# A transformer layer on one core: a new order of loads, banks and copies at its beginning

## The chip, the cores and the metric

The kernel runs on one core of one Trainium2 chip. The metric is the device time of one execution, in microseconds. The core has five engines with their own instruction streams: TensorE (PE, with its weight loads PEld), VectorE (DVE), ScalarE (ACT), GpSimd (POOL) and SyncE (SP). SP, ACT and POOL issue DMAs. Engines wait for one another and for DMAs through semaphores.

## The reference

One layer: attention with a latent key and value of 64 numbers a token, residual and layer norm, then a feed-forward net with weights quantised to four bits, residual and layer norm. There are 16 batches of 256 tokens of 256 channels.

```python
k_eff = (Wdq.T @ Wuq.T @ Wuk).reshape(nh, hs, Lkv)
v_eff = (Wuv.T @ Wo.T).reshape(Lkv, nh, hs).transpose(1, 0, 2)
c_kv = x @ Wdkv.T
q = (x @ Wdq.T @ Wuq.T).reshape(B, T, nh, hs).transpose(0, 2, 1, 3)
q_lat = jnp.einsum('bhtd,hdl->bhtl', q, k_eff)
scores = jnp.einsum('bhtl,bsl->bhts', q_lat, c_kv) / jnp.sqrt(jnp.float32(hs))
...
attn = jax.nn.softmax(scores, axis=-1)
ctx = jnp.einsum('bhts,bsl->bhtl', attn, c_kv)
y = jnp.einsum('bhtl,hld->bhtd', ctx, v_eff)
...
x = _layernorm(x + attention(x))
x = _layernorm(x + gelu(x @ quantised(up_kernel) + up_bias) @ quantised(down_kernel) + down_bias)
```

## The kernel before

There are two parts. The first does attention for the 16 batches, with the quantising of one slice of the feed-forward weights per batch beside it; the second does the feed-forward net in eight units of 512 tokens. The change touches the beginning of the first part only.

**Order of work.** Every engine has a stream that is written out by hand as a `step(i, s)`. In step s an engine does pieces of up to five batches: `now` is batch s, `nxt` is s+1, `far` is s+2, `farther` is s+3, `old` is s-1. A step has twelve slots u. Steps -3 to 3 are unrolled, so that conditions such as `s == -2` hold at the beginning alone. A stream is executed strictly in order, and so a waiting instruction holds back all that stands behind it on its engine.

**A batch's way.** `x_transposes` puts x^T of a batch into a bank of PSUM (TensorE, PROJ[0], which is bank 4). `save_xT` copies it to SBUF (ScalarE). `down_projection` multiplies it by Wdq and Wdkv into PROJ[1] (bank 5); the result is called cc. `save_cc` rounds it into cc2 (ScalarE), and `cc_low_part` takes the rest (VectorE). Two DMAs of SP, the stacking of cc, put that rest on other partitions of cc2 and count `cc_stacked`. `projection` makes q into PROJ[1] and k into PROJ[0]. ScalarE, VectorE and GpSimd split q and k into three bf16 parts (hi, mid, lo), and twelve DMAs of 128 KB copy the parts into rows of `q_stk` and `k_stk` (`stk_loaded`). For batch 0 five of the twelve are issued by ScalarE (`stack_k`), the others by SP. `first_scores` multiplies the stacks; VectorE takes maxima (`maxima`), a row of which goes back through `nmT` and a DMA into `q_stk`, and `second_scores` gives what ScalarE exponentiates.

**The start.** Weights are loaded, transposed and multiplied with one another (the fold: wuqT, woT, foldT, then `wq2`, `wv2`, `wk2`). TensorE does this fold, x^T and cc of batch 0, and waits until the whole fold is done (`fold_sb` 9, `fold_high` 5) before step -2. Step -2 does q and k of batch 0 and x^T and cc of batch 1. Step -1 does the first scores of batch 0 in its slots, q and k of batch 1 in slots 1 and 2, and ends in slot 11; step 0 begins with the first scores of batch 1. POOL makes masks, an identity and constant rows (`thr_q`, `thr_k`), and six DMAs of POOL copy these rows into the three buffers of the stacks.

Of the kernel before, what the change touches and what calls it, by code (L numbers as in the profile page):

```python
# [28 lines left out]
P = 128  # L29
# [16 lines left out]
def mk_layer(nc, x, Wdq, Wuq, Wdkv, Wuk, Wuv, Wo, up_w, up_b, dn_w, dn_b, out):  # L46
# [37 lines left out]
    with ExitStack() as top:  # L84
# [23 lines left out]
        ffn_loaded = sem("ffn_loaded")  # L108
        const_made = sem("const_made")
        rows_set = sem("rows_set")  # L110
        thr_made, thr_set = sem("thr_made"), sem("thr_set")
# [64 lines left out]
        with ExitStack() as pa:  # L176
# [64 lines left out]

            def per_block(t):
                return t[:].unsqueeze(2).to_broadcast([P, 256 // BLK, BLK])

            with nc.Block() as block:

                @block.sync
                def _(sp):
# [14 lines left out]
                    def step(i, s):  # L263

                        if live(i, s + 3) and not (i is None and s + 3 < 2):
# [14 lines left out]
                        if live(i, s + 2):  # L280
# [25 lines left out]
                        if i is None and s == -3:  # L306
                            sp.dma_start(w_raw[:, 0:CC * F], up_w.rearrange("(c p) f -> p c f", p=P)).then_inc(ffn_loaded, 16)
# [10 lines left out]
                def _(pe):  # L318
# [72 lines left out]
                    def x_transposes(b):  # L391
                        pe.wait_ge(x_loaded[b.m], (b.round + 1) * 16)
                        if b.after(1):
                            pe.wait_ge(k_rest, b.n)
                        for c in range(CC):
                            for t in range(TB):
                                last = nc.tensor.transpose(PROJ[0][:, c * T + t * P:c * T + (t + 1) * P],
# [3 lines left out]
                    def down_projection(b):  # L401
# [3 lines left out]
                        elif b.after(1):  # L405
                            pe.wait_ge(q_rest, b.n)
                        for c in range(CC):
                            last = mm(PROJ[1][:, 0:T], wdT[:, c, :], xT[:, c, :], start=c == 0, stop=c == CC - 1)
                        last.then_inc(cc_ready, 1)

                    def projection(b, w, which, ps, ready):

                        pe.wait_ge(cc_stacked[b.m], (b.round + 1) * 32)
                        if ps is PROJ[0] and b.after(4):
# [59 lines left out]
                    def step(i, s):  # L474
                        old, now, nxt, far, farther = (Batch(i, s + k) for k in (-1, 0, 1, 2, 3))
                        has_old, has_now, has_nxt, has_far, has_farther = (live(i, s + k) for k in (-1, 0, 1, 2, 3))
                        for u in range(U):
# [19 lines left out]
                            if u == 1 and has_far:  # L497
                                projection(far, wq2, 0, PROJ[1], q_ready)
# [45 lines left out]
                    pe.wait_ge(fold_sb, 3)  # L544
# [5 lines left out]
                    pe.wait_ge(fold_sb, 4)  # L550
# [3 lines left out]
                    pe.wait_ge(fold_sb, 9)  # L554
                    pe.wait_ge(fold_high, 5)
# [5 lines left out]
                def _(act):  # L561
# [3 lines left out]
                    def stack_k(b):  # L565

                        for part, done in enumerate((k_hi, k_mid)):
                            act.wait_ge(done, b.n + 1)
                            for r in range(NPROD):
                                if K_PARTS[r] == part:  # L570
                                    act.dma_start(
# [761 lines left out]
```

## Time and profile before

| | |
|---|---|
| median of 3 runs | 466.54 us (464.39 to 470.07) |
| the profiled execution | 464.81 us, its span 463.1 us |
| PE, DVE, ACT, POOL busy | 400.0, 373.0, 295.4, 165.4 us |
| first scores of batch 0 begin | 29.5 us |
| first scores of batch 1 begin | 45.7 us |

Busy time counts instructions of an engine; an idle engine counts only where another waits for it. The profiled execution has 1.7 us between its span and its time.

### The profile page before, as it was taken

The page shows a single profiled execution, that of the slowest core. Times are in us where ns is not written, and L with a number is a line of the kernel's source. Part 1 is how long each engine was busy: PE and PEld are TensorE (multiplying, and loading weights), DVE is VectorE, ACT ScalarE, POOL GpSimd, SP SyncE. Part 2 cuts the span into 40 slices and gives each one's busy share as a digit, 9 for nine tenths or more (in the row PEclk, how much of TensorE's full clock was granted, in tenths as well). Part 3 has the DMA queues.
Part 4 walks back from the last instruction along what each step waited for, and adds up shares of the span by engine and source line. Part 5 has one row for each costly group of instructions (what it writes and reads, how often), then busy time and mean ns, then how long its engine had stood idle before and what let it go on. Part 6 is the DMA issues. An engine that isn't in the chain of part 4 may idle for free. (4 is left out here: it accounts for less than half of the span.)

```text
span 463.1 us, 13482 instructions
## 1 busy us (share of the span) xinstructions
PE 400.0 (86%) x4917; PEld 314.6 (68%) x4917; DVE 373.0 (81%) x888; ACT 295.4 (64%) x535; POOL 165.4 (36%) x308
## 2 busy tenths in 40 slices
PE   6348989999999988998999989858999999999980
PEld 4226667776776766676676667436999888888870
DVE  3217889999999999999999998677656886786776
ACT  2213667787786777777678665645777666667650
POOL 8101214333432433333333241234007347347451
PEclk9657899999999999999999998886999999999995
DMA  6695545554545554554454450000000100110112
GB/s 114 147 245 149 147 136 159 140 145 117 159 131 136 140 156 121 142 139 129 128 149 140 108 137 26 4 2 1 1 1 0 47 27 21 45 45 0 47 45 92
DMA packets 47014, 44.25 MB, mean 96 GB/s; under 512 B 5378, under 2 KB 46602, under 8 KB 46960
## 3 DMA queue, kind: packets, MB, share of 16 engines
q1 hardware_dynamic: 45952, 42.42, 32.7%
q0 software_dynamic: 288, 0.42, 1.2%
q10 hardware_dynamic: 720, 0.66, 0.6%
q8 instruction: 37, 0.61, 0.6%
q14 instruction: 17, 0.14, 0.1%
HBM read 11.21 MB, written 4.19 MB: 33 GB/s over the span
## 5 line engine op out<-in xcount | busy, mean ns | idle before, releaser
L583 ACT ACTIVATE p<-bank 128x512 f32<-128x512 f32 x192 | 111.1, 603 | 60.1 <-PE bank L320 59.9
L805 DVE TENSOR_REDUCE nmax<-bank 128x4 f32<-128x512 f32 x192 | 129.1, 680 | 13.3 <-PE bank L320 11.7
L320 PE MATMUL bank<-k_stk,q_stk 103*128 103x128 bf16 x768 | 77.1, 225 | 4.8 <-DVE nmax L805 2.8
L320 PE MATMUL bank<-q_stk,k_stk 106*128 106x128 bf16 x768 | 75.1, 221 | 3.0 <-DMA q_stk<-nmT 3.0
L320 PE MATMUL bank<-p,v_sb 128*32 128x256 f32 (+1 forms) x1024 | 69.3, 343 | 0.1
L1239 DVE TENSOR_TENSOR h_lo<-h_f,h_hi 128x512 fp32r<-128x512 f32 x64 | 52.9, 835 | 19.9 <-ACT h_hi L1136 19.8
L1128 ACT ACTIVATE h_f<-bank,up_bias 128x512 f32<-128x512 f32 x64 | 44.1, 688 | 38.2 <-PE bank L1091 36.3
L1101 PE MATMUL bank<-w_q,h_hi 128*128 128x256 f32 x256 | 65.9, 291 | 0.7 <-DVE h_lo L1239 0.5
L1101 PE MATMUL bank<-w_q,h_lo 128*128 128x256 f32 x256 | 63.9, 280 | 0.0
L320 PEld LDWEIGHTS bank<-k_stk,q_stk 103*128 103x128 bf16 x768 | 46.6, 99 | 20.6 <-DVE nmax L805 5.1
L320 PEld LDWEIGHTS bank<-q_stk,k_stk 106*128 106x128 bf16 x768 | 51.4, 99 | 5.8 <-DMA q_stk<-nmT 3.6
L1091 PE MATMUL bank<-x1T_hi,w_q 128*128 128x512 f32 x128 | 51.5, 402 | 1.5 <-DVE x1T_lo L1234 1.5
L1101 PEld LDWEIGHTS bank<-w_q,h_hi 128*128 128x128 f32 x256 | 48.1, 188 | 6.3 <-DVE h_lo L1239 3.0
L745 POOL TENSOR_TENSOR q_part<-q_r,q_part 128x512 bf16<-128x512 f32 x16 | 18.6, 1161 | 93.3 <-ACT q_part L631 93.3
L1091 PE MATMUL bank<-x1T_lo,w_q 128*128 128x512 f32 x128 | 51.3, 401 | 0.0
L1101 PEld LDWEIGHTS bank<-w_q,h_lo 128*128 128x128 f32 x256 | 48.2, 188 | 1.9
L320 PE MATMUL bank<-mask_qk,ident_bf 128*32 128x128 bf16 x512 | 31.1, 226 | 13.0 <-DVE nmax L805 12.9
L1136 ACT ACTIVATE h_hi<-h_f 128x512 fp32r<-128x512 f32 x64 | 40.5, 633 | 2.0
L751 POOL TENSOR_TENSOR resid<-yn,xr 128x256 f32 (+1 forms) x32 | 23.2, 728 | 46.2 <-DVE yn L858 46.2
L320 PEld LDWEIGHTS bank<-p,v_sb 128*32 128x32 f32 x1024 | 20.4, 108 | 20.7 <-ACT p L583 6.5
L320 PEld LDWEIGHTS bank<-mask_qk,ident_bf 128*32 128x32 bf16 x512 | 14.3, 96 | 29.0 <-DVE nmax L805 22.3
L320 PE MATMUL bank<-mask_kq,ident_bf 128*32 128x128 bf16 x512 | 30.6, 222 | 0.1
(147 smaller groups left out, 719.3 us busy)
## 6 DMA issues: line engine op xcount, KB each, us to landing
q_stk<-q_part SPq DMA_DIRECT2D x96, 128.0 KB, 2.4
k_stk<-k_part SPq DMA_DIRECT2D x91, 128.0 KB, 2.4
x_in<-in_L_attn_x_dram SPq DMA_DIRECT2D x16, 256.0 KB, 3.5
xr<-in_L_attn_x_dram SPq DMA_DIRECT2D x16, 256.0 KB, 3.5
out_dram<-y SPq DMA_DIRECT2D x8, 512.0 KB, 3.0
cc<-cc_low SPq DMA_DIRECT2D x32, 64.0 KB, 2.0
w_raw<-in_L_ffn_up_kernel_dram SPq DMA_DIRECT2D x1, 1024.0 KB, 6.2
w_raw<-n_L_ffn_down_kernel_dram SPq DMA_DIRECT2D x1, 1024.0 KB, 7.5
```

What stands on the lines that cost most here:

```text
L320: return nc.tensor.matmul(o, lhsT, rhs, start=start, stop=stop, **kw)
L583: nc.scalar.activation(dst, PS2[u % 2][:, :].rearrange("p (h q) -> p h q", h=G), ACT.Exp, scale=SCALE).then_inc(exp_done, 1)
L745: pool.tensor_tensor(part[:, :, :], rest[:, :, :], mid[:, :, :], ALU.subtract).then_inc(done, 1)
L751: pool.tensor_tensor(resid[:, bass.ds(b.n * TB + t, 1), :], yn[:, t:t + 1, :], xr[b.m][:, t:t + 1, :], ALU.add).then_inc(resid_done, 1)
L805: nc.vector.tensor_reduce(nmax[:, u % 3, h0:h0 + G], PS1[u % 2][:, :].rearrange("p (h k) -> p h k", h=G), axis=AX_X, op=ALU.max, negate=Tr ...
L1091: last = nc.tensor.matmul(UP[f % 2][:, :], wq_up[:, c, f * P:(f + 1) * P], part[b.m][:, c, :], start=k == 0, stop=k == 3)
L1101: last = nc.tensor.matmul(DN[t][:, 0:C], part[f % 4][:, t * P:(t + 1) * P], wq_dn[:, f, :], start=f == 0 and part is h_hi, stop=f == FC - ...
L1128: nc.scalar.activation(h_f[f % 4][:], UP[f % 2][:, :], ACT.Gelu_apprx_tanh, bias=up_bias[:, f:f + 1]).then_inc(h_done, 1)
L1136: nc.scalar.activation(h_hi[f % 4][:], h_f[f % 4][:], ACT.Copy).then_inc(h_hi_done, 1)
L1239: nc.vector.tensor_tensor(h_lo[f % 4][:], h_f[f % 4][:], h_hi[f % 4][:].bitcast(F32), ALU.subtract).then_inc(h_lo_done, 1)
```

## The change

On VectorE the rest of batch 0's cc and the second part of wq2 move ahead of two copies of the fold. On TensorE the wait for the whole fold is split: q of batch 0 waits for wq2 alone, k of batch 0 for the rest. x^T and cc of batch 1 go to banks 3 and 2, and no longer wait for q and k of batch 0 to leave banks 4 and 5; ScalarE then saves x^T of batch 1 in slot 2, and its cc in slot 4, ahead of `stack_k`, which keeps three of its five DMAs (the two of k's mid part go to SP). ScalarE issues the loads of Wuq, Wuk and Wuv at the very start; the x of batches 1 and 2 are loaded early by SP. POOL copies the constant rows of the first stack at once, before it makes the masks, and those of the other two when cc of batch 0 is stacked. The load of the up weights moves from step -3 to step -2, behind the stacking of cc of batch 1; the load of the down weights and bias from step -2 to step 0.

```diff
@@ SP @@
                     sp.dma_start(x_in[0][:], x_v[:, 0:TB, :]).then_inc(x_loaded[0], 16)
-                    sp.dma_start(wuq2[:, :, 0:L], Wuq.rearrange("(c p) l -> p c l", p=P)).then_inc(wuq_loaded, 16)
                     sp.dma_start(wo, Wo.rearrange("(c p) m -> p c m", p=P)).then_inc(wo_loaded, 16)
-                    sp.dma_start(wuk2[:, :, 0:L], Wuk.rearrange("(c p) l -> p c l", p=P)).then_inc(wuk_loaded, 16)
-                    sp.dma_start(wuv2[:, :, 0:L], Wuv.rearrange("(c p) l -> p c l", p=P)).then_inc(wuv_loaded, 16)
+                    sp.dma_start(x_in[1][:], x_v[:, TB:2 * TB, :]).then_inc(x_loaded[1], 16)
                     sp.dma_start(up_b_rows[:], up_b.rearrange("(f p) -> f p", p=P)).then_inc(up_b_loaded, 16)
-                    sp.dma_start(x_in[1][:], x_v[:, TB:2 * TB, :]).then_inc(x_loaded[1], 16)
+                    sp.dma_start(x_in[2][:], x_v[:, 2 * TB:3 * TB, :]).then_inc(x_loaded[2], 16)
...
-                                    if stk is k_stk and part < 2 and i is None and s == -2:
+                                    if stk is k_stk and part < 1 and i is None and s == -2:
...
-                        if i is None and s == -2:
-                            sp.dma_start(w_raw[:, CC * F:], dn_w.rearrange("(f p) c -> p f c", p=P)).then_inc(ffn_loaded, 16)
-                            sp.dma_start(dn_bias[:], dn_b.partition_broadcast(P)).then_inc(ffn_loaded, 16)
...
-                        if i is None and s == -3:
-                            sp.dma_start(w_raw[:, 0:CC * F], up_w.rearrange("(c p) f -> p c f", p=P)).then_inc(ffn_loaded, 16)
+                        if i is None and s == -2:
+                            sp.dma_start(w_raw[:, 0:CC * F], up_w.rearrange("(c p) f -> p c f", p=P)).then_inc(up_loaded, 16)
+                        if i is None and s == 0:
+                            sp.dma_start(w_raw[:, CC * F:], dn_w.rearrange("(f p) c -> p f c", p=P)).then_inc(dn_loaded, 16)
+                            sp.dma_start(dn_bias[:], dn_b.partition_broadcast(P)).then_inc(dn_loaded, 16)
@@ TensorE @@
+            def x_bank(b):
+                return bank[3] if b.known == 1 else PROJ[0]
+            def cc_bank(b):
+                return bank[2] if b.known == 1 else PROJ[1]
...
-                            if b.known == 0:
-                                pe.wait_ge(thr_set, 6 * 16)
+                            if b.known is not None and b.known < 3:
+                                pe.wait_ge(thr_set[b.m], 2 * 16)
...
-                        if b.after(1):
+                        if b.after(2):
                             pe.wait_ge(k_rest, b.n)
...
                         if b.after(2):
                             pe.wait_ge(v_saved, b.n - 1)
-                        elif b.after(1):
-                            pe.wait_ge(q_rest, b.n)
...
-                                projection(far, wk2, 1, PROJ[0], k_ready)
+                                if s == -2:
+                                    pe.wait_ge(fold_sb, 9)
+                                    pe.wait_ge(fold_high, 5)
+                                projection(far, wk2, 1, PROJ[0], k_ready, k_rest)
...
-                    pe.wait_ge(fold_sb, 9)
-                    pe.wait_ge(fold_high, 5)
+                    pe.wait_ge(fold_high, 2)
@@ GpSimd @@
+                    pool.wait_ge(thr_made, 2)
+                    thresholds(0)
...
+                    pool.wait_ge(cc_stacked[0], 2 * 16)
+                    for t in (1, 2):
+                        thresholds(t)
```

VectorE at the start of the program, before. `p0` holds the fold's tiles: the copies from banks 1, 2 and 3 are wuqT, woT and foldT; the number in a name is its buffer.

```order
L952 COPY p0<-bank1 128x256 [waits fold_ps]
L948 COPY p0<-p0 128x2x64 [waits wuk_loaded]
L948 COPY p0<-p0 128x2x64 [waits wuv_loaded]
L952 COPY p0<-bank2 128x512 [waits fold_ps]
L964 COPY up_bias<-bank0 128x8
L952 COPY p0<-bank3 128x512 [waits fold_ps]
L969 TENSOR_TENSOR wq2_part1<-bank1,wq2_part0 128x128 [waits fold_high]
L969 TENSOR_TENSOR wq2_part1<-bank1,wq2_part0 128x128
L841 TENSOR_TENSOR cc_low<-bank5,cc2_0 128x256 [waits cc_high]
L973 TENSOR_TENSOR wv2_part1<-bank6,wv2_part0 128x2x8x16 [waits fold_high]
```

The same place now:

```order
L966 COPY p0<-bank1 128x256 [waits fold_ps]
L962 COPY p0<-p0 128x2x64 [waits wuk_loaded]
L962 COPY p0<-p0 128x2x64 [waits wuv_loaded]
L979 TENSOR_TENSOR wq2_part1<-bank1,wq2_part0 128x128 [waits fold_high]
L979 TENSOR_TENSOR wq2_part1<-bank1,wq2_part0 128x128
L855 TENSOR_TENSOR cc_low<-bank5,cc2_0 128x256 [waits cc_high]
L966 COPY p0<-bank2 128x512 [waits fold_ps]
L983 COPY up_bias<-bank0 128x8
L966 COPY p0<-bank3 128x512 [waits fold_ps]
L987 TENSOR_TENSOR wv2_part1<-bank6,wv2_part0 128x2x8x16 [waits fold_high]
```

The two parts of wq2 and cc_low went ahead of the copies of woT and foldT.

ScalarE in step -2, before: the hi and mid parts of q and k of batch 0, the five DMAs of `stack_k`, and x^T and cc of batch 1.

```order
L626 ACTIVATE q_part0<-bank5 128x512 [waits q_ready]
L626 ACTIVATE k_part0<-bank4 128x512 [waits k_ready]
L631 ACTIVATE q_part1<-q_r 128x512 [waits q_rest]
L631 ACTIVATE k_part1<-k_r 128x512 [waits k_rest]
L571 DMA k_stk0<-k_part0 16x8x512 [waits k_hi]
L571 DMA k_stk0<-k_part0 16x8x512 x2
L571 DMA k_stk0<-k_part1 16x8x512 [waits k_mid]
L571 DMA k_stk0<-k_part1 16x8x512
L603 ACTIVATE xT<-bank4 128x512 [waits cc_ready,xT_ready]
L611 ACTIVATE cc2_1<-bank5 128x512 [waits cc_ready]
```

The same place now:

```order
L631 ACTIVATE q_part0<-bank5 128x512 [waits q_ready]
L631 ACTIVATE k_part0<-bank4 128x512 [waits k_ready]
L608 ACTIVATE xT<-bank3 128x512 [waits cc_ready,xT_ready]
L636 ACTIVATE q_part1<-q_r 128x512 [waits q_rest]
L636 ACTIVATE k_part1<-k_r 128x512 [waits k_rest]
L616 ACTIVATE cc2_1<-bank2 128x512 [waits cc_ready]
L576 DMA k_stk0<-k_part0 16x8x512 [waits k_hi]
L576 DMA k_stk0<-k_part0 16x8x512 x2
```

x^T and cc of batch 1 went ahead of the DMAs, and two DMAs left this queue.

## Rows read from the trace of the kernel before

**Rows 1.** Busy time by stretch: PE, PEld, DVE, ACT, POOL; PEclk, DMA share, GB/s.

```profile
4.00:8.00 4.00, 3.17 (x11) 1.93 (x11) 2.23 (x5) 1.03 (x3) 4.00 (x11) 1.00 0.78 215
...
16.00:18.00 2.00, 0.00 (x0) 0.00 (x0) 0.00 (x0) 0.00 (x0) 0.00 (x0) 0.50 0.35 60
...
141.00:160.00 19.00, 17.98 (x304) 13.09 (x303) 18.19 (x44) 14.06 (x28) 6.85 (x10) 1.00 0.50 133
```

**Rows 2.** Timeline of SP's queue: start us, us, engine line operation, tiles.

```profile
60.27 0.59 SPq L269 DMA_DIRECT2D x_in<-in_L_attn_x_dram  x1
...
65.09 0.80 SPq L278 DMA_DIRECT2D q_stk<-nmT  x1
...
80.73 0.81 SPq L278 DMA_DIRECT2D q_stk<-nmT  x1
```

**Rows 3.** Timeline of all engines, 6 to 14 us (brackets: idle before, releaser).

```profile
6.76 0.76 POOL L735 DMA_DIRECT2D k_stk<-thr_k  x1
...
6.96 2.05 PE L320 MATMUL bank<-xT,wdT 128*128 128x256 f32 x4
...
9.04 0.60 ACT L611 ACTIVATE cc<-bank 128x512 fp32r<-128x512 f32 x1 [1.04 <-PE bank L320]
...
9.88 0.60 POOL L737 DMA_DIRECT2D q_stk<-thr_q  x1
...
11.79 0.41 DVE L841 TENSOR_TENSOR cc_low<-bank,cc 128x256 fp32r<-128x256 f32 x1
...
12.78 2.45 SPq L304 DMA_DIRECT2D cc<-cc_low  x1
13.19 0.49 DVE L979 TENSOR_TENSOR wk_part<-bank,wk_part 128x128 fp32r<-128x128 f32 x2 [0.50 <-ACT wk_part L697]
```

**Rows 4.** DMA issues in flight near 10, 15 and 44.5 us: KB each, us to landing.

```profile
q_stk<-thr_q POOLq DMA_DIRECT2D x1, 56.0 KB, 8.0
```

```profile
cc<-cc_low SPq DMA_DIRECT2D x1, 64.0 KB, 5.5
```

```profile
cc<-cc_low SPq DMA_DIRECT2D x2, 64.0 KB, 2.0
```

**Rows 5.** Timeline of all engines, 18 to 30 us.

```profile
18.40 1.19 PE L320 MATMUL bank<-cc,wq_part 128*128 128x256 f32 x4 [5.73 <-DMA cc<-cc_low]
...
19.39 1.05 PE L320 MATMUL bank<-cc,wk_part 128*128 128x256 f32 x4
...
21.85 3.40 ACTq L571 DMA_DIRECT2D k_stk<-k_part  x5
...
21.95 1.09 PE L397 MATMUL bank<-ident,x_in 128*128 128x128 f32 x4 [1.50 <-DVE k_r L833]
...
24.18 0.60 SPq L292 DMA_DIRECT2D k_stk<-k_part  x1
...
25.36 0.60 ACT L603 ACTIVATE xT<-bank 128x512 f32<-128x512 f32 x1 [2.89 <-issue]
...
26.01 2.07 PE L320 MATMUL bank<-xT,wdT 128*128 128x256 f32 x4 [2.97 <-ACT xT L603]
...
28.12 0.60 ACT L611 ACTIVATE cc<-bank 128x512 fp32r<-128x512 f32 x1 [2.16 <-PE bank L320]
...
29.50 0.80 PE L320 MATMUL bank<-k_stk,q_stk 103*128 103x128 bf16 x6 [1.19 <-DMA k_stk<-k_part]
```

**Rows 6.** DMA issues in flight near 25 us: KB each, us to landing.

```profile
w_raw<-n_L_ffn_down_kernel_dram SPq DMA_DIRECT2D x1, 1024.0 KB, 7.5
...
k_stk<-k_part ACTq DMA_DIRECT2D x1, 128.0 KB, 4.9
```

**Rows 7.** Timeline of TensorE, 33 to 46 us.

```profile
33.40 1.22 PE L320 MATMUL bank<-cc,wq_part 128*128 128x256 f32 x4 [2.89 <-DMA cc<-cc_low]
...
40.71 1.13 PE L320 MATMUL bank<-xT,wdT 128*128 128x256 f32 x4
...
45.67 0.62 PE L320 MATMUL bank<-k_stk,q_stk 103*128 103x128 bf16 x8 [0.78 <-DMA k_stk<-k_part]
```

More of the change, by code:

```diff
@@ L107, in mk_layer @@
         doubled = sem("doubled")
-        ffn_loaded = sem("ffn_loaded")
+        up_loaded, dn_loaded = sem("up_loaded"), sem("dn_loaded")
         const_made = sem("const_made")
         rows_set = sem("rows_set")
-        thr_made, thr_set = sem("thr_made"), sem("thr_set")
+        thr_made, thr_set = sem("thr_made"), [sem(f"thr_set{t}") for t in range(3)]
         fold_ps = sem("fold_ps")
@@ L263, in step @@
                     def step(i, s):
-                        if live(i, s + 3) and not (i is None and s + 3 < 2):
+                        if live(i, s + 3) and not (i is None and s + 3 < 3):
                             b = Batch(i, s + 3)
@@ L404, in down_projection, with projection @@
                             pe.wait_ge(v_saved, b.n - 1)
-                        elif b.after(1):
-                            pe.wait_ge(q_rest, b.n)
                         for c in range(CC):
-                            last = mm(PROJ[1][:, 0:T], wdT[:, c, :], xT[:, c, :], start=c == 0, stop=c == CC - 1)
+                            last = mm(cc_bank(b)[:, 0:T], wdT[:, c, :], xT[:, c, :], start=c == 0, stop=c == CC - 1)
                         last.then_inc(cc_ready, 1)
-                    def projection(b, w, which, ps, ready):
+                    def projection(b, w, which, ps, ready, rest):
                         pe.wait_ge(cc_stacked[b.m], (b.round + 1) * 32)
+                        if b.known == 1:
+                            pe.wait_ge(rest, 1)
                         if ps is PROJ[0] and b.after(4):
@@ L497, in step @@
                             if u == 1 and has_far:
-                                projection(far, wq2, 0, PROJ[1], q_ready)
+                                projection(far, wq2, 0, PROJ[1], q_ready, q_rest)
                             if u == 1 and has_now:
@@ L548, in _ @@
                     last.then_inc(fold_ps, 1)
-                    pe.wait_ge(fold_sb, 4)
+                    pe.wait_ge(fold_sb, 6)
                     for m in range(CC):
@@ L565, in stack_k @@
                     def stack_k(b):
[L567 to L571, printed above, removed]
-                                        k_stk[b.m][r:MROW:NPROD, :, :].rearrange("d (h c) t -> d h (c t)", c=CC),
-                                        kp[part][:, :, :].rearrange("p c t -> p (c t)")).then_inc(stk_loaded[b.m], 16)
+                        act.wait_ge(k_hi, b.n + 1)
+                        for r in range(NPROD):
+                            if K_PARTS[r] == 0:
+                                act.dma_start(
+                                    k_stk[b.m][r:MROW:NPROD, :, :].rearrange("d (h c) t -> d h (c t)", c=CC),
+                                    kp[0][:, :, :].rearrange("p c t -> p (c t)")).then_inc(stk_loaded[b.m], 16)
                     def exponentials(b, u):
@@ L672, in step @@
                                 if i is None and s == -2:
+                                    save_cc(farther)
                                     stack_k(far)
-                            if u == 5 and has_farther:
+                            if u == (2 if i is None and s == -2 else 5) and has_farther:
                                 save_xT(farther)
-                            if u == 7 and has_farther:
+                            if u == 7 and has_farther and not (i is None and s == -2):
                                 save_cc(farther)
@@ L681, in heads_inner @@
                         return t.rearrange("p (c h d) -> p c d h", c=CC, h=HC)
+                    for w2, w, loaded in ((wuq2, Wuq, wuq_loaded), (wuk2, Wuk, wuk_loaded), (wuv2, Wuv, wuv_loaded)):
+                        act.dma_start(w2[:, :, 0:L], w.rearrange("(c p) l -> p c l", p=P)).then_inc(loaded, 16)
                     save_xT(Batch(None, 0))
@@ L962, in _ @@
                     double(wuv2, wuv_loaded)
-                    copy(woT, bank[2][:, :].rearrange("p (c j) -> p c j", c=CC), 3)
-                    nc.vector.tensor_copy(up_bias[:], bank[0][:, C:C + FC])
-                    copy(foldT, bank[3][:, :].rearrange("p (c j) -> p c j", c=CC), 4)
                     dve.wait_ge(fold_high, 2)
@@ L971, in _ @@
                     cc_low_part(Batch(None, 0))
+                    copy(woT, bank[2][:, :].rearrange("p (c j) -> p c j", c=CC), 3)
+                    nc.vector.tensor_copy(up_bias[:], bank[0][:, C:C + FC])
+                    copy(foldT, bank[3][:, :].rearrange("p (c j) -> p c j", c=CC), 4)
                     dve.wait_ge(fold_high, 3)
```

32 lines of the change are left out of this document (17 added, 15 removed).

## The prediction

> **What bounds the kernel now.** I read the busy times by stretch first. From the second step of attention on, VectorE is busy 18.19 of 19 us [rows 1], and the row of maxima goes back into the stack every 15.6 us, as from 65.09 to 80.73 [rows 2]. That rhythm and the feed-forward part behind it are not touched, so the change is worth what it moves the start of this rhythm, and nothing it does off that path counts. The place to look at is the first 46 us, and there the timeline and the landing times of DMAs. From 16 to 18 us no engine does anything at all [rows 1], so a DMA is what everybody waits for. TensorE waits 5.73 us for the stacking of cc of batch 0 before it makes q [rows 5], then 1.19 us for the last k stack before the first scores at 29.50 [rows 5], then 2.89 us for the stacking of cc of batch 1 before it makes q of batch 1 at 33.40 [rows 7]. The first scores of batch 1 stand at 45.67 [rows 7]; from there on the rhythm runs. The gain is therefore followed through four points: cc of batch 0 stacked, q and k, first scores of batch 0, q of batch 1.
>
> **The loads at the start, worth nothing or a little less.** Wuq on ScalarE's queue lands earlier, but its user on TensorE stands behind the transposes of x, which wait for x itself, and ends no later than the save of x^T that the down projection at 6.96 waits for [rows 3]. So "q weights first" saves nothing there. Against it, Wuk and Wuv (128 KB) now come ahead of x instead of behind it. At the 215 GB/s of that stretch [rows 1] this is 0.6 us if all of it stands ahead, 0 if none does. I take 0.3 us. ScalarE's three issues (3.40 us for five such [rows 5], so some 2.0 us) are over before its first use at 6 us.
>
> **Cc of batch 0, some 5 us.** It is saved at 9.04 to 9.64, but VectorE takes its rest only at 11.79, since the two copies of the fold and wq2 stand ahead [rows 3]. Now only wq2 does, whose first part ScalarE finishes before it saves cc at 9.04. So the rest begins at 9.7 instead of 11.79, less the 0.3: 1.8 us sooner, and SP issues the second stacking DMA at 11.0 instead of 12.78. That DMA then took 5.5 us, while six DMAs of constant rows of POOL, issued from 6.76 to 9.88 [rows 3], were under way, the last of which took 8.0 us [rows 4], to 17.9. A stacking DMA took 2.0 us later [rows 4]. Now only two of the six are issued before it, at some 3.5 and 4.2 us, since POOL makes no masks ahead of them. Had they the 8.0 us of the last one, they would end at 12.2, so the landing is between 2.0 and 4.4 us (twice the 2.0 and a bit; 5.5 needs all six). I take 2.4, near the free row: stacked at 13.4. TensorE's part of the fold ends at about 13.1, since woT and foldT are copied some 0.5 us later than before. So q begins at 13.4 instead of 18.40, **5.0 us sooner**, between 3.0 and 5.4.
>
> **K of batch 0.** Its second part of wk2 ended at 14.2 (13.19 and twice 0.49 [rows 3]), goes 0.5 us later, and is no longer hidden behind the wait for cc: k begins at 14.8 instead of 19.39. If TensorE runs at the same 1.05 us [rows 5], k is ready at 15.9, 4.5 us sooner.
>
> **The stacks of batch 0 and the chain of batch 1.** Before, ScalarE issued five DMAs of 3.40 us from 21.85 on, and only then saved x^T at 25.36; the down projection of batch 1 ended at 28.1 and its cc was saved at 28.12 [rows 5]. Now x^T has its own bank: transposes 15.9 to 17.0, saved at 17.7 (1.09 and 0.60 us [rows 5]), down projection (2.07 us [rows 5]) 17.8 to 19.9, saved at 20.5. The mid parts of q and k fit in between. Queued behind this save on ScalarE are the three DMAs of k's hi part: 20.6, 21.2 and 21.9 instead of a last one near 24.6. SP takes over k's mid part and ends with k's lo part at 21.5 instead of 24.18 [rows 5], then issues the stacking of cc of batch 1 at 22.1 and 22.7, and only then the 1 MB of up weights. A stack DMA issued into a free system lands in about the 2.0 us of the stacking; the last ones before took 4.9 [rows 6], with the down weights behind them and eleven others beside them. The eleven are still there, as are four DMAs of constant rows, issued after 13.4 and, by the six before (11.1 us from first issue to last landing), under way to about 21. So first scores of batch 0 stand between 24.2 and 26.8; I take 25.5, in the middle, **4.0 us sooner** than 29.50. A cost that would be new: if the constant rows hold SP's issues as the 2.45 us issue at 12.78 shows [rows 3], the lo part goes later by up to as much; that is inside the range.
>
> **Q of batch 1.** Two first scores (1.0 us) stand ahead of it. Cc of batch 1 is issued at 22.7 and lands by 26.2 even with 3.5 us, so q begins at 26.5 instead of 33.40: the wait of 2.89 us goes, and the gain is **6.9 us**, between 5.2 and 8.1. What is late next is the chain q, k, splits, SP's twelve issues: 12.3 us from 33.40 to 45.67 [rows 7], unchanged, with VectorE's twelve maxima beside it. The up weights lie beside its beginning instead of the down weights.
>
> **The down weights.** In step 0 SP now issues 1 MB and the bias ahead of the x loads that were at 60.27 and the row of maxima at 65.09 [rows 2]. The load took 7.5 us [rows 6], the distance is 4.8 us, so up to 2.7 us, and at least 0, are put on second scores of batch 1, part of which the three-slot lead hides. I take 0.5, near zero, since that load ran beside the stacks of batch 0 and this one does not. ScalarE's wait for the up weights at step 0 is long met.
>
> Sum: 6.9 - 0.5 = **6.4 us** off 464.81, which is 458.4 on the scale of this execution. The median of the runs is 1.7 us above it, so the same gain gives 460.1 there; I forecast **459.0** between them. Two per cent, 9.3 us, is about what a measurement of this kernel can tell from no change.
>
> **Rivals.** *The constant rows strike the stacks instead* (chance 0.2). The six held the stacking of cc up by 3.5 us (5.5 against 2.0 [rows 4]); now four of them run just when twelve stack DMAs start. If they hold these by the same 3.5 us beyond my 25.5, first scores begin at 29.0, and the gain at q of batch 1 is 33.40 - 30.0 = 3.4, less 0.5: 461.9. For it: the transfers moved only 60 GB/s while nothing else ran [rows 1]. Against it: most of the stack issues come after 18 us, when half of the four are done. The Trainium skill (DMA: Bandwidth & Descriptors, Queues, rings and completion order) says that each DMA engine takes the queues that have work in turn, packet by packet, so a later issue only chooses whom POOL's packets delay; by this rule the rival gains in weight, and the 5.5 us of the stacking agrees with it.
>
> *TensorE's clock comes back sooner* (0.15). It was granted 0.50 at 16 to 18 us [rows 1], the lower of its levels 1.2 and 2.4 GHz, after TensorE stood idle from 12.7 on (18.40 less 5.73 [rows 5]). The down projection took 2.07 us then and 1.13 at the higher level [rows 5, 7]. With the pause gone, four such pieces of step -2 and as many of step -1 could shorten by up to 0.9 us each, of which some 3 us are on the path: gain 9.4, 455.4. Against it: the same product took 2.05 us at 6.96 [rows 3], when the column of the clock showed 1.00 from 4 to 8 us [rows 1], so TensorE at work was not at once quick. The Trainium skill (TensorE: Matmul & The Clock Gate, Part 1) has the clock fall after idle time, which is what the row at 16 us agrees with.
>
> *The down weights hold up step 0* (0.05). Their 1 MB, bias and two x loads are 1.6 MB ahead of the row of maxima on one queue. At the load's own 140 GB/s (1 MB in 7.5 us) that is 11.7 us from 53.4, to 65.1, and the row would land at 67.1 where the gain would have it at 60.2: 6.9 us lost against 6.9 won, and with stacks of the next batch behind them a little more: 466. It decides from 4.8 us of transfer on, the distance in the queue. Against it: the 215 GB/s of 4 to 8 us [rows 1] show that loads run faster than that; at this rate 2.8 us would be lost.
>
> *It does not do what it says* (0.05): cc is stacked no earlier since x comes late and the two early constant-row DMAs take the engines: no gain, 464.8.
>
> **How the numbers follow.** My forecast has 0.55. The gain is 4 to 8 us in it: 456.8 to 460.8, on the median's scale up to 462.5. Range 455.2 to 463.5: it takes in the clock's case and the constant rows' case and leaves out the last two. Over 2% faster needs 9.3 us: most of half of the clock's case and the far end of mine, 0.15. Slower by over 2% would need 9 us lost: 0.03. Within 2%: 0.82.
>
> **What would show it.** Right: no stretch without work between 13 and 18 us; q of batch 0 near 13.4, first scores near 25.5, q of batch 1 directly behind two first scores with no wait for cc, first scores of batch 1 near 39, the second row of maxima 6 to 7 us before 65.09. Wrong: stack DMAs of over 5 us; the stacking of cc of over 4 us; a wait for the row of maxima in step 0 that grew.

## The result

| | before | changed |
|---|---|---|
| median of 20 runs each | 466.77 us (464.39 to 470.07) | 464.31 us (460.86 to 467.02) |
| the profiled execution | 464.81 us, span 463.1 | 463.79 us, span 462.1 |
| mean granted clock of it | 0.941 | 0.952 |

The ratio of the two is 0.9946, 95% interval 0.9925 to 0.9966: faster by 2.5 us (1.6 to 3.5), where 6.4 to 7.5 were forecast, and outside the range. Ratios below are to the kernel before, run on the same chip, with such an interval.

**The start.** Timeline of the changed kernel, 4 to 30 us, all engines, to be read against [rows 3, 5, 7]:

```profile
5.95 1.11 PE L401 MATMUL bank<-ident,x_in 128*128 128x128 f32 x4 [1.09 <-DMA x_in<-in_L_attn_x_dram]
...
7.84 2.05 PE L324 MATMUL bank<-xT,wdT 128*128 128x256 f32 x4 [0.35 <-ACT xT L608]
...
10.55 0.42 DVE L855 TENSOR_TENSOR cc_low<-bank,cc 128x256 fp32r<-128x256 f32 x1 [1.32 <-ACT cc L616]
...
11.55 0.60 SPq L305 DMA_DIRECT2D cc<-cc_low  x1
...
13.88 0.61 POOL L733 DMA_DIRECT2D k_stk<-thr_k  x1 [5.19 <-DMA cc<-cc_low]
...
13.91 0.82 PE L324 MATMUL bank<-cc,wq_part 128*128 128x256 f32 x4
...
15.32 0.74 PE L324 MATMUL bank<-cc,wk_part 128*128 128x256 f32 x4 [0.59 <-DVE wk_part L993]
15.39 7.03 SPq L296 DMA_DIRECT2D q_stk<-q_part  x5
...
15.67 0.60 POOL L735 DMA_DIRECT2D q_stk<-thr_q  x1
...
17.23 1.13 PE L324 MATMUL bank<-xT,wdT 128*128 128x256 f32 x4 [0.74 <-ACT xT L608]
...
18.40 0.60 ACT L616 ACTIVATE cc<-bank 128x512 fp32r<-128x512 f32 x1 [0.18 <-PE bank L324]
18.41 3.61 ACTq L576 DMA_DIRECT2D k_stk<-k_part  x3
...
24.49 0.61 SPq L296 DMA_DIRECT2D k_stk<-k_part  x1
...
28.33 1.01 PE L324 MATMUL bank<-k_stk,q_stk 103*128 103x128 bf16 x8 [9.80 <-DMA k_stk<-k_part]
...
29.10 1.20 PE L324 MATMUL bank<-cc,wq_part 128*128 128x256 f32 x4
```

Up to 18.4 us the change does what was hoped: q of batch 0 begins at 13.91 instead of 18.40, 4.5 us sooner, and the cc of batch 1 is saved at 18.40 instead of 28.12 [rows 5]. Then TensorE waits 9.80 us for the last stack, and first scores begin 1.2 us sooner, not 4.0. The row to look at is SP's: five issues take 7.03 us where six took 3.88 before. Taken one by one, the first took 0.64 us and the four others, from 16.08 on, 6.35. They coincide with POOL's constant rows, issued from 13.88 to 16.3.

The transfers of the changed kernel from 14 to 24 us: queues (packets, MB, share of the time of 16 engines), then issues (KB, median us to landing):

```profile
q0 software_dynamic: 192, 0.28, 36.8%
q1 hardware_dynamic: 636, 0.59, 21.3%
...
q_stk<-q_part SPq DMA_DIRECT2D x6, 128.0 KB, 4.1
...
q_stk<-thr_q POOLq DMA_DIRECT2D x2, 56.0 KB, 6.6
```

The constant rows (q0 is POOL's queue, q1 SP's) are less than half of SP's bytes, yet take more of the engines' time: 36.8% of 16 engines in 10 us over 192 packets is 0.31 us a packet, against 0.05 for SP's.

Busy time by stretch, columns as in [rows 1]:

```profile
16.00:18.00 2.00, 1.26 (x9) 0.94 (x7) 0.78 (x2) 1.91 (x4) 0.49 (x2) 1.00 0.93 65
...
22.00:24.00 2.00, 0.00 (x0) 0.00 (x0) 0.00 (x0) 0.00 (x0) 0.00 (x0) 0.50 1.04 270
...
44.00:52.00 8.00, 7.32 (x66) 5.66 (x66) 5.02 (x12) 5.05 (x10) 1.52 (x2) 0.50 0.52 143
...
60.00:66.00 6.00, 3.76 (x60) 2.73 (x57) 4.61 (x12) 3.56 (x8) 0.00 (x0) 1.00 0.97 300
141.00:160.00 19.00, 17.76 (x303) 13.05 (x302) 18.19 (x44) 13.85 (x27) 6.98 (x10) 1.00 0.47 129
```

The stretch without work moved from 16 to 22 us. From 16 to 18 the DMA engines are 93% busy and move 65 GB/s: the time goes into POOL's packets. From 60 to 66, in step 1, they are 97% busy, with TensorE at 3.76 of 6 us. From 141 to 160 VectorE is busy 18.19 us, as before.

**After the start.** First scores of batch 1 begin at 41.97 instead of 45.67 [rows 7]: 3.7 us won. SP's issues of the row of maxima show where it is lost again; a step is measured here from one of them to the next. Before, they stood at 48.71, and at 65.09 and 80.73 [rows 2]:

```profile
48.71 0.87 SPq L278 DMA_DIRECT2D q_stk<-nmT  x1
```

Timeline of SP's queue, changed kernel:

```profile
44.86 0.87 SPq L282 DMA_DIRECT2D q_stk<-nmT  x1
...
58.31 0.59 SPq L310 DMA_DIRECT2D w_raw<-n_L_ffn_down_kernel_dram  x1
...
62.98 0.80 SPq L282 DMA_DIRECT2D q_stk<-nmT  x1
...
80.50 0.80 SPq L282 DMA_DIRECT2D q_stk<-nmT  x1
```

The lead is 3.85, then 2.1, then 0.2 us: step 0 took 18.1 us instead of 16.4, step 1 took 17.5 instead of 15.6. In step 0 the granted clock is 0.50 from 44 to 52 us, the lower level, after TensorE had waited 2.44 us for a stack ahead of 41.97; before, only the stretch of 46 to 50 us is low, at 0.58:

```profile
46.00:48.00 2.00, 1.72 (x16) 1.26 (x13) 1.57 (x5) 0.17 (x1) 0.00 (x0) 0.65 0.80 248
48.00:50.00 2.00, 2.00 (x21) 1.48 (x20) 1.13 (x3) 1.20 (x4) 0.00 (x0) 0.50 0.07 24
```

In step 1 second scores wait 2.5 us for the row of maxima, issued behind the down weights, instead of 0.7. The waits of 56 to 84 us, in the kernel before and in the changed one (us in total, times, longest):

```profile
PE bank L320 <- DMA q_stk<-nmT: 0.7, 1, 0.7
```

```profile
PE bank L324 <- DMA q_stk<-nmT: 2.5, 1, 2.5
```

### The profile page after: what moved, and what is told of

It reads as the page before. It is cut to its first block and busy times, and to the rows that moved or that the text cites. A ratio compares the mean times of both kernels' runs of the same rounds, so it can differ in the third digit from the quotient of the medians.

```text
span 462.1 us, 13486 instructions
## 1 busy us (share of the span) xinstructions
PE 397.6 (86%) x4917; PEld 313.5 (68%) x4917; DVE 370.7 (80%) x888; ACT 295.6 (64%) x535; POOL 165.2 (36%) x308
## 5 line engine op out<-in xcount | busy, mean ns | idle before, releaser
L819 DVE TENSOR_REDUCE nmax<-bank 128x4 f32<-128x512 f32 x192 | 129.0, 680 | 24.0 <-PE bank L324 22.3
L324 PEld LDWEIGHTS bank<-k_stk,q_stk 103*128 103x128 bf16 x768 | 46.2, 99 | 30.8 <-issue 12.8
L324 PEld LDWEIGHTS bank<-mask_qk,ident_bf 128*32 128x32 bf16 x512 | 14.3, 96 | 28.6 <-DVE nmax L819 22.3
```

The costliest lines, as they stand in the source:

```text
L324: return nc.tensor.matmul(o, lhsT, rhs, start=start, stop=stop, **kw)
L819: nc.vector.tensor_reduce(nmax[:, u % 3, h0:h0 + G], PS1[u % 2][:, :].rearrange("p (h k) -> p h k", h=G), axis=AX_X, op=ALU.max, negate=Tr ...
```

## The experiments

Three suspects: **the constant rows** (POOL's DMAs hold SP's and ScalarE's stack issues), **the down weights** (ahead of the row of maxima), **the clock** (TensorE's pauses ahead of step -1 and step 0). Profiles of kernels that are alike up to q of batch 0 differ by 2 to 3 us there (it begins between 13.4 and 16.5 us), so stretches are compared, and totals by ratios.

### The constant rows

**All six early**, ahead of POOL's masks as the first two are:

```diff
-                    thresholds(0)
+                    for t in range(3):
+                        thresholds(t)
...
-                    pool.wait_ge(cc_stacked[0], 2 * 16)
-                    for t in (1, 2):
-                        thresholds(t)
```

> Changed kernel, but all six constant-row DMAs of POOL are issued at once, before the masks, none after the stacking of cc. Theory: POOL's four late DMAs hold SP's issues of the q stacks, since the second and third of these took 2.7 and 2.1 us to issue while the constant rows were under way and 0.65 us after. Then the five issues from 15.4 on take some 3.5 us instead of 7.0, and first scores of batch 0 begin at about 25.5 instead of 28.3, unless the six now hold the stacking of cc, which then lands later than 13.9. Rival: the twelve stack DMAs are limited by their own bytes; the issues stay at about 7 us and first scores at about 28. Second rival: the start is won and the time is not, because step 0 and step 1 give it back as they did; then the ratio to before stays at 0.9946.

463.53 us, 0.9934 (0.9905 to 0.9963). SP's five issues take 3.41 us again, but the stacking of cc takes 5.1 us instead of 2.0. TensorE's timeline:

```profile
17.17 1.20 PE L324 MATMUL bank<-cc,wq_part 128*128 128x256 f32 x4 [2.58 <-DMA cc<-cc_low]
...
28.30 1.01 PE L324 MATMUL bank<-k_stk,q_stk 103*128 103x128 bf16 x8 [6.24 <-DMA k_stk<-k_part]
```

Q is 3.3 us later than in the changed kernel, first scores at the same time: the cost moved from the q stacks to the cc stacking.

**Copied by POOL's DMAs** from the first stack, in long runs of 8 KB a partition instead of broadcast pieces, to ask if the pieces are what costs:

```diff
-                    pool.wait_ge(cc_stacked[0], 2 * 16)
+                    pool.wait_ge(thr_set[0], 2 * 16)
                     for t in (1, 2):
-                        thresholds(t)
+                        pool.dma_start(k_stk[t][MROW:ROWS, :, :], k_stk[0][MROW:ROWS, :, :]).then_inc(thr_set[t], 16)
+                        pool.dma_start(q_stk[t][MROW:SROW, :, :], q_stk[0][MROW:SROW, :, :]).then_inc(thr_set[t], 16)
```

> Changed kernel, but the constant rows of stacks 1 and 2 are not broadcast in pieces of 512 bytes; they are copied from the finished rows of stack 0, 8 KB a partition, by four DMAs of POOL, as soon as those have landed (about 8 us). Theory: it is the many small pieces that fill the DMA engines, not the bytes; the copies are done by 12 us, the stacking of cc still lands at about 13.9, SP's five issues from 15.4 on take about 4 us, of which some is waiting for the mid part, instead of 7.0, and first scores of batch 0 begin at 25 to 26 instead of 28.3. Rival: the stacks are limited by their own bytes: first scores stay near 28. Since the down weights still stand in step 0, part of what is won may go there; ratio to before 0.988 to 0.993.

464.18 us, 0.9946 (0.9913 to 0.9979): no gain. The copies were issued from 10.35 on, so they were not done by 12 as expected and ran beside the stacking of cc, which took 4.6 us; q began at 17.83 and first scores at 28.45. Long runs do not make a packet cheaper: the 128 packets of POOL took 17.1% of 14 us of 16 engines, 0.30 us each again. There are fewer of them than the 192 above, so this is no proof that the pieces cost nothing.

**Copied by VectorE**, which waits there, so that two DMAs of constant rows are left:

```diff
-                    pool.wait_ge(cc_stacked[0], 2 * 16)
-                    for t in (1, 2):
-                        thresholds(t)
@@ VectorE, step -2, behind cc_low of batch 1 @@
+                            dve.wait_ge(thr_set[0], 2 * 16)
+                            for t in (1, 2):
+                                nc.vector.tensor_copy(k_stk[t][MROW:ROWS, :, :], k_stk[0][MROW:ROWS, :, :]).then_inc(thr_set[t], 1)
+                                nc.vector.tensor_copy(q_stk[t][MROW:SROW, :, :], q_stk[0][MROW:SROW, :, :]).then_inc(thr_set[t], 1)
```

> Changed kernel, but the constant rows of stacks 1 and 2 are copied by VectorE from the rows of stack 0, behind the rest of cc of batch 1, and no DMA carries them. VectorE has nothing else to do from 19.5 to 28 us. Theory: constant rows on DMAs cost the start some 3 us wherever they stand (early ones held up the stacking of cc, late ones the stacks); with none of them under way, cc is stacked by 14, SP's five issues take some 4 us, and first scores of batch 0 begin at 25 instead of 28.3, 9.3 us behind the first q stack as in the kernel before and in the run with early rows. Rival: the stacks need 12 to 13 us by themselves once they start at 15.4; first scores stay at 28. The down weights still stand in step 0, so the ratio may show little of it: 0.985 to 0.993.

460.65 us, 0.9888 (0.9858 to 0.9918), clear of the changed kernel's interval (0.9925 to 0.9966). Timeline of SP and TensorE:

```profile
14.11 0.82 PE L324 MATMUL bank<-cc,wq_part 128*128 128x256 f32 x4
...
15.59 3.53 SPq L296 DMA_DIRECT2D q_stk<-q_part  x5
...
24.95 1.01 PE L324 MATMUL bank<-k_stk,q_stk 103*128 103x128 bf16 x8 [6.22 <-DMA k_stk<-k_part]
```

Cc and q as in the changed kernel, and first scores 3.4 us sooner, at 24.95. From SP's first stack issue to first scores it is 9.2 to 9.4 us here, in the kernel before and with all rows early, and 12.9 in the changed kernel. In three more profiles with rows at the changed kernel's place it is 11.1, 11.5 and 12.8, so the four DMAs cost between 1.7 and 3.7 us there; the stacks were issued latest where it is least. The four copies take 5.3 us of an idle VectorE. Step 1 then lost 3.9 us (19.5 instead of 15.6), with a wait of 3.1 us for the row of maxima.

**Staged**: POOL broadcasts the rows of the second stack when the twelve stack DMAs of batch 0 have landed, of the third when those of batch 1 have.

```diff
+                        if i is None and s in (-2, -1):
+                            pool.wait_ge(stk_loaded[s + 2], 16 * 2 * NPROD)
+                            thresholds(s + 3)
```

> Changed kernel, but POOL broadcasts the constant rows of stack 1 only when all twelve stack DMAs of batch 0 have landed, and those of stack 2 when those of batch 1 have. Theory: first scores of batch 0 at 25 as with no rows on DMAs, but the rows of stack 1 then meet the stacking of cc and the up weights, those of stack 2 the loads of step 0: part of the 3 us comes back one step later, first scores of batch 1 at 39 to 40 instead of 42. Rival: the same as in the run with copies by VectorE.

463.03 us, 0.9921 (0.9889 to 0.9952). The stacks of batch 0 went undisturbed (9.4 us), but step 0 took 18.3 us and step 1 19.0. In step 0 the granted clock was 0.50 from 44 to 48 us, as in the changed kernel; nothing else was tried on it.

### The down weights

**With the up weights**, in step -2 (`s == 0` becomes `s == -2`).

> Changed kernel, but the down weights and bias are loaded right behind the up weights, in step -2, not in step 0. Theory: the 1.9 us that step 1 lost (62.6 to 80.1 between the rows of maxima against 64.7 to 80.3 before) are the row of maxima of batch 1 landing late behind the down weights; they come back: step 1 takes 15.6 to 16.0 us, and the time is 1.5 to 2 us under the changed kernel, ratio to before about 0.991. Rival: something else paces step 1 and the third row of maxima stays near 80; ratio unchanged at 0.9946. The step before may lose some time, as the stacks of batch 1 now run beside two loads.

463.16 us, 0.9947 (0.9919 to 0.9976). The wait for the row of maxima is 0.7 us and step 1 takes 15.65 again, but the ratio is the changed kernel's: no gain. The profiled execution, 461.18 us, is the second fastest of its twelve; where the others lost it again is not shown.

**With the up weights, and all rows early.**

> Changed kernel with both edits: constant rows all early, and the down weights behind the up weights. If both causes are real and independent, the gains add: 2 to 3 us at first scores and 1.9 us in step 1, ratio to before about 0.985. If the later steps absorb whatever the start wins, the ratio is that of the better of the two alone.

463.77 us, 0.9933 (0.9903 to 0.9963): nothing beyond the rows alone, and not the 0.985 expected if the gains add.

**In four parts**, 256 KB behind the stacks of each of steps 0 to 3, with the bias loaded beside the up weights and ScalarE's waits moved to match:

```diff
-                        if i is None and s == 0:
-                            sp.dma_start(w_raw[:, CC * F:], dn_w.rearrange("(f p) c -> p f c", p=P)).then_inc(dn_loaded, 16)
...
+                        if i is None and s in range(4):
+                            dn_v = dn_w.rearrange("(f p) c -> p f c", p=P)
+                            sp.dma_start(w_raw[:, CC * F + s * 512:CC * F + (s + 1) * 512].rearrange("p (f c) -> p f c", c=C),
+                                         dn_v[:, 2 * s:2 * s + 2, :]).then_inc(dn_loaded, 16)
```

> Changed kernel, but the down weights are loaded in four pieces of 256 KB at the end of SP's steps 0 to 3, and the bias with the up weights. Theory: the row of maxima of batch 1 waits for what is left of the 1 MB ahead of it (TensorE waited 2.5 us for it in the changed kernel, 5.1 us with extra work in front of step 0, 0.7 us with the down weights loaded earlier); with 256 KB ahead the wait is about 1 us and steps 1 to 4 take 15.6 to 16.6 us. Ratio to before about 0.990. Rival: the wait comes from the x loads and the stacks, not from the weights; step 1 stays at 17.5 us.

461.99 us, 0.9911 (0.9882 to 0.9939), which overlaps the changed kernel's. SP's queue:

```profile
43.70 0.87 SPq L282 DMA_DIRECT2D q_stk<-nmT  x1
...
61.10 0.80 SPq L282 DMA_DIRECT2D q_stk<-nmT  x1
...
76.75 0.81 SPq L282 DMA_DIRECT2D q_stk<-nmT  x1
```

Step 1 is 15.65 us, the wait 0.7: its loss is the down weights'. Step 0 stays long at 17.4.

**Both suspects removed.** In parts, with rows copied by POOL:

> Both edits: constant rows copied from stack 0, down weights in four pieces. If the two losses are what stood between forecast and result, the third row of maxima comes 5 to 7 us sooner than before the change (80.3), and the ratio to before is 0.984 to 0.988. If a third thing, the granted clock in step 0, takes it back, the second row of maxima is still some 18 us behind the first.

461.52 us, 0.9885 (0.9847 to 0.9924). In parts, with rows copied by VectorE:

> Constant rows copied by VectorE, and the down weights in four pieces in steps 0 to 3. If the constant rows on DMAs and the down weights in one piece are the two terms that were too small in the forecast, this version gives what was forecast: first scores of batch 0 near 25, of batch 1 near 39, third row of maxima near 74, ratio to before 0.980 to 0.986. Rival: the clock in step 0 takes some 2 us of it: ratio 0.986 to 0.990.

460.18 us, 0.9881 (0.9854 to 0.9908). Steps 0 and 1 both take 15.7 us, and the third row of maxima stands at 74.30, 6.4 us sooner than before, although q of batch 0 began only at 16.09 in this profile. By the ratios that is 3.0 us below the changed kernel, and little below VectorE's copies alone.

### The clock

These kernels add products (128x128 by 128x256, a part of the down projection again) whose result nobody reads, where TensorE waits. Each product counts as two instructions in the rows.

**Eight ahead of step 0**, in the changed kernel:

```diff
+                        if i is None and s == 0:
+                            for _ in range(8):
+                                mm(bank[2][:, 0:T], wdT[:, 0, :], xT[:, 0, :])
```

> Changed kernel, with eight extra products of 128x256 on TensorE ahead of step 0, into a bank that is unused there, so that TensorE does not stand idle in the 2.4 us in which it waits for the k stack of batch 1. Theory: the lower granted clock from 42.6 to 52.5 us follows that pause; without it step 0 runs at the higher level and takes 16.4 us instead of 18.1, and the second row of maxima comes about 1.7 us sooner. Rival: the clock falls all the same, or step 0 is paced by the stacks; then step 0 stays near 18 us. Either way step 1 may still lose its time to the down weights.

466.33 us, 0.9997 (0.9965 to 1.003). The clock is 1.00 from 40 to 48 us and step 0 takes 16.6 us instead of 18.1. Step 1 takes 22.3: its row of maxima is issued at 60.94, while the down weights, issued at 57.85, are still under way.

```profile
PE bank L324 <- DMA q_stk<-nmT: 5.1, 1, 5.1
```

The gain in step 0 was won and lost behind it; with TensorE waiting there the clock fell again, to 0.50 from 66 to 72 us.

**Twenty ahead of step -1 and eight ahead of step 0**, with rows copied by POOL and down weights in parts:

> As the run with both edits, with twenty extra products on TensorE ahead of step -1 and eight ahead of step 0, into banks that are unused there. Theory of the clock: the granted clock stays at 1.00 from step -1 to step 1, executions differ less from one another, and the median falls by a further 1 to 2 us. Rival: the extra products only delay the scores that follow them where the wait has become shorter than they are (5.6 us and 2.2 us at the higher level), and the time rises by up to 2 us.

460.62 us, 0.9883 (0.9835 to 0.993): no gain over the same without them that is clear of the spread (456.5 to 464.4 us), though the mean clock rose (median of runs 0.950 to 0.972). The twenty took 8.6 us and were over later than the stacks were there, so the fill itself held first scores up.

**Ten and four**, with rows copied by VectorE and the down weights in parts:

```diff
+                        if i is None and s == -1:
+                            for _ in range(10):
+                                mm(bank[6][:, 0:T], wdT[:, 0, :], xT[:, 0, :])
+                        if i is None and s == 0:
+                            for _ in range(4):
+                                mm(bank[2][:, 0:T], wdT[:, 0, :], xT[:, 0, :])
```

> As the run before it, with ten extra products on TensorE ahead of step -1 and four ahead of step 0, some 0.43 us each, fewer than in the first such run, where twenty held up the first scores. Theory: the granted clock stays at 1.00 from step -1 to step 1, step 0 takes 15 to 16 us instead of 16 to 18, ratio 0.976 to 0.982. Rival: the pauses that are left let the clock fall as before, ratio as in the run without them.

**454.07 us (451.02 to 455.81), 0.9742 (0.9708 to 0.9776)**: faster than both kernels. TensorE's timeline, and its row of 12 to 72 us:

```profile
16.25 5.45 PE L327 MATMUL bank<-xT,wdT 128*128 128x256 f32 x24 [0.74 <-ACT xT L617]
...
23.77 0.61 PE L327 MATMUL bank<-k_stk,q_stk 103*128 103x128 bf16 x8 [1.90 <-DMA k_stk<-k_part]
24.18 0.72 PE L327 MATMUL bank<-cc,wq_part 128*128 128x256 f32 x4
...
36.03 0.61 PE L327 MATMUL bank<-k_stk,q_stk 103*128 103x128 bf16 x8 [0.55 <-DMA k_stk<-k_part]
```

```profile
12.00:72.00 60.00, 51.55 (x684) 39.20 (x683) 49.58 (x104) 33.69 (x67) 14.51 (x16) 1.00 0.62 173
```

The fill ends before the stacks land, q of batch 1 takes 0.72 us instead of 1.20, and the clock stays at its higher level throughout. From first scores of batch 0 to those of batch 1 it is 12.3 us; without the fills it was 13.1, in the changed kernel 13.6.

Not all of the difference can be the fills' work behind these pauses. TensorE's rows without the fills, then with them:

```profile
10.87 5.59 PE L327 MATMUL bank<-p 64*128 64x256 f32 x12
16.09 0.85 PE L327 MATMUL bank<-cc,wq_part 128*128 128x256 f32 x4
```

```profile
10.05 3.22 PE L327 MATMUL bank<-p 64*128 64x256 f32 x12
13.40 0.71 PE L327 MATMUL bank<-cc,wq_part 128*128 128x256 f32 x4
```

The twelve instructions of the fold stand ahead of every fill, yet they took 5.59 us without the fills and 3.22 with them, and q of batch 0 began 2.7 us sooner. The two profiled executions are 4.5 us apart (458.37 and 453.85), so 1.8 us are left behind q. In the five profiles of changed kernels with fills these twelve took 3.05 to 3.22 us, in the ten without between 3.05 and 5.63. Whether the fills bear on that or it is chance was not found.

**Each fill alone**, the ten ahead of step -1:

> Constant rows by VectorE, down weights in four pieces, ten extra products ahead of step -1 only. Theory: the long pause is that before the first scores (6.2 us in the run without fill), after which the clock stood at 0.50 to about 33 us; filled, step -1 runs at the higher level, its pause before step 0 is the 1 to 2 us of the last k stack, too short for the clock to fall. Ratio to before 0.974 to 0.979, near that of both fills (0.9742). Rival: the second pause lets the clock fall alone; ratio 0.982 to 0.986.

455.80 us, 0.9782 (0.9754 to 0.981); and the four ahead of step 0:

> The same with four extra products ahead of step 0 only. Theory: the clock is low through the first half of step -1, as without any fill (to about 33 us), and step 0 runs at the higher level; some 1 to 2 us better than without fill: ratio 0.984 to 0.987 against 0.9881. Rival: this is the pause that counts: ratio near 0.974.

455.66 us, 0.9776 (0.9749 to 0.9804). By the ratios each gives about 1.0%, both 1.4%. The median clock of the runs goes with it: 0.952 without, 0.963 and 0.964 with one, 0.971 with both. The profiled executions don't show the gain of the second: 458.54 us with it was the slowest of its six, 458.37 without it the fastest of its five. A fill did not always hold the clock, either: with the four alone it was 0.59 from 44 to 48 us and step 0 took 17.3 us, and with the ten alone it fell again behind the 1.77 us wait ahead of step 0 (0.75 from 36 to 40 us). Why the two don't add up is open.

**Both fills in the kernel before:**

> The kernel before, with ten extra products ahead of step -1 and four ahead of step 0. In its trace the clock stood at 0.50 from 16 to 39 us and again from 46 to 50 us, but it had no long pause right ahead of step -1 (1.2 us) and waited 5.7 us for the stacking of cc. Theory: the fills stand in the wrong place for it: the clock is low all the same, the products run at the lower level ahead of first scores that only waited 1.2 us, and the time is the same or 1 to 5 us worse: ratio 1.000 to 1.010. Rival: it gains as much from the fills as the changed kernel, and the clock is no part of the difference: ratio 0.985 to 0.990.

464.25 us, 0.9944 (0.9916 to 0.9971), as much as the whole change; the expectation was no gain, its rival 0.985 to 0.990. TensorE's timeline:

```profile
26.05 7.30 PE L320 MATMUL bank<-xT,wdT 128*128 128x256 f32 x24 [2.94 <-ACT xT L609]
...
33.45 0.62 PE L320 MATMUL bank<-k_stk,q_stk 103*128 103x128 bf16 x8
33.95 0.74 PE L320 MATMUL bank<-cc,wq_part 128*128 128x256 f32 x4
...
45.47 0.62 PE L320 MATMUL bank<-k_stk,q_stk 103*128 103x128 bf16 x8 [0.42 <-DMA k_stk<-k_part]
```

The fill, run at the lower level, puts first scores back by 4 us, and yet the first scores of batch 1 come no later than in [rows 7]: the wait for cc of batch 1 is covered, and what follows runs at the higher level, 12.0 us instead of 16.2. This profile ends no sooner, though (465.15 us against 464.81): step 0 took 18.0 us in it, so the gain of the median is not explained by it.

## Why the prediction was wrong

- *The loads at the start.* 0.3 us late was forecast. The transposes of x begin at 5.95; that is 0.9 us later, if measured at the down projection (7.84 against 6.96 [rows 3]). Sign right, size three times too small; whether the three weight loads or the two DMAs of constant rows, now issued early as well, cost that was not tried.
- *Cc of batch 0.* Right in kind: rest at 10.55 (forecast 9.7), landing in 2.0 us (2.4), q at 13.91, 4.5 us sooner (5.0).
- *K.* Right in kind: it waits for wk2, 0.59 us, and begins at 15.32 (forecast 14.8).
- *The stacks of batch 0.* **This step failed.** First scores were put at 25.5, and the hold of POOL's constant rows on SP's issues was taken as "inside the range". Measured: 28.33. With these rows copied by VectorE the same step gave 24.95, so the rest of it was sized within 0.6 us, and the four DMAs cost 3.4 us. This is the first rival; its 3.5 us, worked out from 5.5 against 2.0 [rows 4], was near the price, and 0.2 too small a chance. The nearness is partly luck, as the 3.5 us were those of another DMA held by six. The mistake was to weigh the case by how much of the constant rows would be done by 18 us. What counts is when SP issues: its second issue, at 16.08, was already held. The row that said so was at hand: the issue of 2.45 us at 12.78 [rows 3]. POOL's DMAs cost wherever they stood: early ones held the stacking of cc (5.1 us instead of 2.0), late ones the q stacks (7.03 us of issues instead of 3.53 with VectorE's copies). The Trainium skill (DMA: Bandwidth & Descriptors, Queues, rings and completion order) has each DMA engine take the queues with work in turn, packet by packet; that agrees with these runs, as by it a packet of 0.05 us can wait for one of 0.31 at any time.
- *Q of batch 1.* Right in mechanism: no wait for cc, directly behind first scores, at 29.10. It is late by the step above: 4.3 us won instead of 6.9. The chain behind it, taken as unchanged at 12.3 us, took 12.9, so 3.7 us are left at first scores of batch 1; TensorE waited 2.44 us for the last k stack there.
- *The down weights.* Too small: 0.5 us was forecast, between 0 and 2.7. In the changed kernel's trace step 1 lost 1.9 us, in the five experiments that kept this load whole in step 0 between 1.6 and 6.7. The largest is near the 6.9 of the third rival, but holds a wait of 5.1 us and, behind it, the lower clock. With the load elsewhere or in parts step 1 took 15.65 to 15.8 us in the profiles without fills, so it lost next to nothing. By the ratios of the runs the four parts give 0.35%, 1.6 us, with overlapping intervals.
- *The clock* was a rival for the gain in steps -2 and -1. The higher level did come there: the down projection of batch 1 took 1.13 us at 17.23, not 2.07 [rows 5]. But TensorE then waited 9.80 us at 28.33, its clock fell to 0.50 again (22 to 24 us), and a shorter pause ahead of step 0 left step 0 at the lower level for 8 us. That last term, 1.7 us lost in this trace, stood in no case of the prediction; with the pause filled step 0 took 16.6 us. In kernels without a fill it took between 15.7 and 18.3 us, so the size of the term varies. The Trainium skill (TensorE: Matmul & The Clock Gate, Part 1) has the clock fall after idle time; the kernel with both fills agrees with it, at 1.00 from 12 to 72 us.

Sum by the trace: 4.3 us won at q of batch 1, 3.85 at the first row of maxima, then 1.7 lost in step 0 and 1.9 in step 1, which leaves 0.2 where 6.4 were forecast; the span ends 1.0 us sooner, and the median of the runs is 2.5 lower. With constant rows and down weights out of the way the changed kernel takes 460.18 us, by the ratio 5.6 us less than before (4.3 to 6.8), near the 6.4 to 7.5 forecast.

## What to carry to other kernels

A transfer is not free because it is small and nobody waits for it: ask which issues of other queues fall into its time, and what one of its packets costs; constant data can be copied by an engine that is idle there. When a start is shortened, look for the next queue in which something was placed because it was early enough, as the down weights ahead of the row of maxima. A pause of TensorE can cost twice, for its length and for the lower clock behind it. A few products that nobody reads, over before the awaited data land, were followed by a shorter time, 0.6% less in the kernel before and 1.4% in the one with VectorE's copies and the down weights in parts; only part of that is accounted for by the traces, and too many products held up the scores.

## What the runs showed of the hardware

- A packet of POOL's queue took 0.31 us of a DMA engine's time, one of SP's 0.05; beside POOL's an issue of SP took 2.1 to 2.7 us instead of 0.64, and a 64 KB stacking 4.6 to 5.5 us instead of 2.0.
- Over 32 executions of the kernel before, time and mean granted clock go together: from 463.66 us at 0.948 to 470.28 at 0.931, with a correlation of -0.91. Much of the spread of this kernel's times goes with the clock; which of the two sets the other is not shown.
- Where the column of the clock shows 1.00, up to 18 us, products ran at two speeds: in the changed kernel the down projection took 2.05 us at 7.84 and 1.13 at 17.23, and the same twelve instructions of the fold took 3.39 us there and 5.59 in the kernel with VectorE's copies and the down weights in parts. What decides it was not found.
